# Softmax maxima of one batch: the first of three bf16 parts stays on VectorE, the other two are made on GpSimd

### What is the reference?

```python
def _L1_xattn_ref(query, key, value, Wq, bq, Wk, bk, Wv, bv, Wo, bo):
    ...
    scores = jnp.einsum('bhqd,bhkd->bhqk', Q, K) / jnp.sqrt(jnp.asarray(HEAD_DIM, dtype=jnp.float32))
    attn = jax.nn.softmax(scores, axis=-1)
    out = jnp.einsum('bhqk,bhkd->bhqd', attn, V)
    out = out.transpose(0, 2, 1, 3).reshape(b, -1, D_MODEL)
    return out @ Wo + bo
```

### What was edited?

VectorE no longer copies the turned maxima from PSUM to SBUF. It casts the first bf16 part straight from PSUM and subtracts that part from PSUM into a buffer of fp32 rests, two operations in place of six; the two buffers alternate by batch. These two operations stand behind the first maximum of the next batch (for the last batch, behind its own last maximum). GpSimd casts the second part from the rest, subtracts it and casts the third part. `to_tokens` waits for VectorE's subtraction (`am_rest`) in place of the third part, and the DMAs wait for the part that they carry, each on a semaphore of its own.

```diff
--- before.py
+++ after.py
@@ -1470,6 +1470,8 @@
         as_ps = sem("as_ps")
         as_used = sem("as_used")
         am_ps = sem("am_ps")
+        am_rest = sem("am_rest")
+        am_mid = sem("am_mid")
         am_parts = sem("am_parts")
         am_row = [sem("am_row0"), sem("am_row1")]
         at_ps = sem("at_ps")
@@ -1630,7 +1632,7 @@
                 e.wait_ge(ao_sb, b + 1)
                 if b or f:
                     e.wait_ge(ah_sb, 2 * b + f)
-                e.wait_ge(am_parts, 3 * min(b + 2 + f, NB))
+                e.wait_ge(am_rest, min(b + 2 + f, NB))
                 for g in range(4):
                     m = e.transpose(ps[:, 6, g * P:(g + 1) * P], Ox[:, g * S + f * P:g * S + (f + 1) * P], K("ident"))
                 m.then_inc(ac_ps, 1)
@@ -1722,6 +1724,13 @@
                     e.wait_ge(pq_step, 2 * (b - 1) + c + 1)
                 split_queries(e, b, qp_ok[1], wait_rest)
             e.tensor_tensor(xb[:, :, :], xN[:, :, :], abr[:, 1:2, :].broadcast_to([P, NT, D]), ALU.add).then_inc(pq_step, 1)
+            for b in range(NB):
+                e.wait_ge(am_rest, b + 1)
+                e.tensor_copy(mb[:, b % 2, 1, :], mt[:, b % 2, :]).then_inc(am_mid, 1)
+                e.wait_ge(am_mid, 2 * b + 1)
+                e.tensor_tensor(mt[:, b % 2, :], mt[:, b % 2, :], mb[:, b % 2, 1, :], ALU.subtract).then_inc(am_mid, 1)
+                e.wait_ge(am_mid, 2 * b + 2)
+                e.tensor_copy(mb[:, b % 2, 2, :], mt[:, b % 2, :]).then_inc(am_parts, 1)
 
         def dve_softmax(e):
             e.wait_ge(ld_l1, 16 * N_L1)
@@ -1745,17 +1754,12 @@
                 e.tensor_reduce(mS[:, b % 2, c:c + 2], ps[:, SBANK[s % 3], :].rearrange("p (f k) -> p f k", f=HALVES),
                                 AX.X, ALU.max, negate=True).then_inc(as_used, 1)
 
-            def parts_of_max(b):
+            def first_part_of_max(b):
                 e.wait_ge(am_ps, b + 1)
                 if b >= 2:
                     e.wait_ge(am_row[b % 2], 96 * (b // 2))
-                o = mb[:, b % 2]
-                done(e.tensor_copy(mt[:, 0, :], ps[0:32, 6, 0:P]))
-                for i in range(3):
-                    e.tensor_copy(o[:, i, :], mt[:, min(i, 1), :]).then_inc(am_parts, 1)
-                    if i < 2:
-                        e.wait_ge(am_parts, 3 * b + i + 1)
-                        done(e.tensor_tensor(mt[:, 1, :], mt[:, i, :], o[:, i, :], ALU.subtract))
+                done(e.tensor_copy(mb[:, b % 2, 0, :], ps[0:32, 6, 0:P]))
+                e.tensor_tensor(mt[:, b % 2, :], ps[0:32, 6, 0:P], mb[:, b % 2, 0, :], ALU.subtract).then_inc(am_rest, 1)
 
             def normalise(b, f):
                 e.wait_ge(ac_ps, 2 * b + f + 1)
@@ -1767,11 +1771,13 @@
             for b in range(NB):
                 for r in range(NSJ):
                     maxima(b * NSJ + r)
+                    if r == 0 and b:
+                        first_part_of_max(b - 1)
                     if r == 2 and b >= 3:
                         normalise(b - 3, 1)
                     if r == NSJ - 2 and b >= 2:
                         normalise(b - 2, 0)
-                parts_of_max(b)
+            first_part_of_max(NB - 1)
             for b, f in ((NB - 3, 1), (NB - 2, 0), (NB - 2, 1), (NB - 1, 0), (NB - 1, 1)):
                 normalise(b, f)
             e.wait_ge(pq_step, 2 * (NB - 1) + 1)
@@ -1804,8 +1810,8 @@
                                     qp[64 * i:64 * i + 64, c, b * S:(b + 1) * S]).then_inc(slot_ld[b], 16)
 
         def load_max(e, b, sides):
-            for c in range(3):
-                e.wait_ge(am_parts, 3 * b + c + 1)
+            for c, (ready, count) in enumerate(((am_rest, b + 1), (am_mid, 2 * b + 1), (am_parts, b + 1))):
+                e.wait_ge(ready, count)
                 for i in sides:
                     row = 64 * i + NR + c
                     e.dma_start(Qt[b][row:row + 1, :, :].rearrange("o h (f t) -> o (h f) t", f=2),
```

### Where does the old version spend its time?

The page is one execution under the profiler, slowest core; times in us unless marked ns, Lnnn a source line. Parts: engine busy times, 40 slices in busy tenths (PEclk is TensorE's granted clock), DMA queues, the critical chain, the costliest instruction groups (busy, mean ns, idle before and its releaser), DMA issues.

```text
span 472.5 us, 8226 instructions
## 1 busy us (share of the span) xinstructions
PE 336.2 (71%) x3084; PEld 200.6 (42%) x3084; DVE 256.7 (54%) x830; ACT 152.4 (32%) x275; POOL 109.6 (23%) x139
## 2 busy tenths in 40 slices
PE   1950066647799381797488939798777779999992
PEld 0440044445587150486155636322223354444461
DVE  2489744377558962264475776988881164000005
ACT  4699011101354012253031011216677534211220
POOL 1039999000000006777900000800000000000000
PEclk9995555557599675799589968857999989999997
DMA  8998400050000101620420000210000000000001
GB/s 152 239 187 209 107 18 19 18 182 1 0 2 0 79 1 39 153 69 17 123 56 1 2 1 0 57 36 13 2 2 4 1 0 2 0 0 0 1 0 44
DMA packets 33494, 21.74 MB, mean 46 GB/s; under 512 B 7703, under 2 KB 30879, under 8 KB 33456
## 3 DMA queue, kind: packets, MB, share of 16 engines
q1 hardware_dynamic: 31024, 19.62, 17.4%
q0 software_dynamic: 928, 1.06, 0.8%
q10 hardware_dynamic: 1504, 0.55, 0.6%
HBM read 15.65 MB, written 4.60 MB: 43 GB/s over the span
## 4 chain that ended last, share of the span: by engine, by line
PE 56%; DVE 26%; issue 5%; DMA 4%; POOL 4%; ACT 3%; SPq 1%; DVEq 0%; POOLq 0%; ACTq 0%
PE ps L1866 12%; PE ps L356 4%; PE ps L1582 4%; PE ps L1623 3%; DVE work L410 3%; PE ps L579 3%; DVE mS L1745 3%; PE ps L375 2%; POOL y_tok L1029 2%; DVE S L560 2%; DVE ps L417 2%; PE ps L1259 2%; PE ps L609 2%; PE ps L915 2%; PE ps L598 2%
## 5 line engine op out<-in xcount | busy, mean ns | idle before, releaser
L356 PE MATMUL ps<-cb 128*128 128x256 bf16 (+1 forms) x165 | 37.0, 377 | 39.3 <-DMA xs_scr<-xNe,pos 12.0
L1866 PE MATMUL ps<-work,arena 128*128 128x512 f32 x128 | 55.1, 592 | 0.0
L356 PEld LDWEIGHTS ps<-cb 128*128 128x128 bf16 x165 | 18.7, 117 | 57.5 <-issue 18.7
L1745 DVE TENSOR_REDUCE mS<-ps 128x2 f32<-128x512 f32 x64 | 40.2, 680 | 4.3 <-PE ps L1582 4.1
L1692 ACT ACTIVATE work<-ps 128x512 f32<-128x512 f32 x64 | 35.9, 597 | 20.1 <-PE ps L1610 19.2
L1866 PEld LDWEIGHTS ps<-work,arena 128*128 128x128 f32 x128 | 24.3, 190 | 30.6 <-issue 30.6
L349 DVE TENSOR_TENSOR zN<-ps,xNe 128x512 f32<-128x512 f32 x4 | 2.8, 692 | 63.3 <-PE ps L1873 59.7
L384 ACT COPY xT<-ps 128x512 f32<-128x512 f32 x10 | 5.9, 585 | 78.1 <-PE ps L375 78.1
L1024 POOL DMA_INDIRECT xs_scr<-xNe,pos x8 | 7.9, 987 | 98.3 <-DVE pos L1133 96.2
L1890 ACT ACTIVATE work<-ps,fsc 128x512 f32<-128x512 f32 x16 | 10.3, 687 | 45.9 <-PE ps L1866 45.9
L591 PE MATMUL ps<-cst,zN 32*128 32x32 f32 x64 | 5.2, 406 | 27.7 <-ACT work L490 27.7
(11 more groups left out here) (302 smaller groups left out, 750.0 us busy)
## 6 DMA issues: line engine op xcount, KB each, us to landing
w<-in_w SPq DMA_DIRECT2D x1, 1792.0 KB, 17.6
w<-in_w SPq DMA_DIRECT2D x2, 896.0 KB, 9.9
xs_scr<-zero SPq DMA_DIRECT2D x1, 1354.5 KB, 14.2
arena<-xs_scr SPq DMA_DIRECT2D x3, 451.5 KB, 4.9
arena<-in_h1T SPq DMA_DIRECT2D x1, 1024.0 KB, 5.7
arena<-in_h2T SPq DMA_DIRECT2D x1, 1024.0 KB, 7.8
work<-in_b SPq DMA_DIRECT2D x1, 896.0 KB, 4.4
k_scr<-work SPq DMA_DIRECT2D x8, 96.0 KB
```

Of the source, the lines that this page charges most:

```text
L356: e.matmul(ps[:, bank, 0:cols], ident_bf, cb[:, P:P + cols], start=True, stop=True)
L1745: e.tensor_reduce(mS[:, b % 2, c:c + 2], ps[:, SBANK[s % 3], :].rearrange("p (f k) -> p f k", f=HALVES), AX.X, ALU.max, negate=True).then_ ...
L1866: i = e.matmul(ps[:, j % 8, :], wt[:, k, m * P:(m + 1) * P], src[:, blk, k, :], start=(k == 0), stop=(k == 3))
```

### How long did it take before?

| | |
|---|---|
| time, median of 3 runs | 474.75 us (473.38 to 475.79) |
| time of the profiled execution, and its span | 474.31 us, 472.5 us |
| TensorE busy, granted clock | 336.2 us (71%), 0.818 of full speed |
| VectorE busy | 256.7 us (54%) |
| ScalarE busy | 152.4 us (32%) |
| GpSimd busy | 109.6 us (23%) |
| share of the chain that ended last: TensorE, VectorE | 56%, 26% |
| the 64 maxima (L1745) | 40.2 us busy, 680 ns each |

### Faster or slower?

About level: a run takes 0.43% less time than it did.

| | before | after |
|---|---|---|
| time, median of 20 runs each | 473.35 us (470.86 to 476.72) | 471.50 us (468.41 to 474.37) |
| ratio after to before | | 0.9957, 95% interval 0.9938 to 0.9975 |
| profiled execution, time and span | 474.31 us, 472.5 us | 471.09 us, 469.2 us |
| VectorE busy, instructions | 256.7 us, 830 | 255.0 us, 814 |
| GpSimd busy, instructions | 109.6 us, 139 | 113.5 us, 151 |

The kernel became faster by 0.43%, with an interval of 0.25 to 0.62%: about 2.0 us. The two profiled spans differ by 3.3 us, but not all of that is the change.

The account below looks back on a forecast made before the run. TensorE and VectorE were taken to bind the softmax in turns, with the splitting of maxima on the path. Gains of 0.9, 1.1 and 1.1 us made 3.1, less a little for moved waits: 471.8 us, between 470.4 and 474.0.

Parts of the forecast that it names:

- likeliest class of the prediction: Whole kernel: faster by over 0.5%, chance 0.64; within 0.5% had 0.31 and slower 0.05.
- First hand-over: After the first batch's maxima are turned: no gain, as TensorE is held by its four filler matmuls, 1.91 us.
- Second hand-over: From the second batch's turned maxima to the next maximum: 0.9 us gained, 1.58 less 0.6, a little lost to TensorE's mix.
- Third and fourth: Transposes waiting at these batches: 1.1 us each, from 0.59 idle plus part of the maxima, and from 1.79 less 0.6.
- The six row loads: DMA issues after the split: 3.66 us anyway, GpSimd's three operations under 2.0 us, so the last part is ready about in time.
- The strongest way to a slower kernel: GpSimd's parts some 3 us late, rows land late, three batches each wait about 1.5 us more than won: about 477 us.

### Why was the prediction right about the way and the place, and too large in size?

**What was forecast and what came.** The prediction was a kernel about 3.0 us faster, at 471.8 us, as VectorE's splitting of the maxima leaves the path at three of four hand-overs (the places where a batch's maxima have been turned by TensorE, are split and loaded, and the next batch begins). The kernel came out faster by 0.43% (interval 0.25 to 0.62%), about 2.0 us, at 471.50 us against 473.35 us. The cause was right. That the forecast time lies 0.3 us from the measured one is luck: it was counted from a median of three runs, 474.75 us, and twenty runs gave 473.35 us, 1.4 us less, while the gain came out about 1 us smaller than forecast. The likeliest class of the prediction, faster by over 0.5%, was not met: the gain by the ratio lies within 0.5%, which had been given a chance of 0.31.

**Main cause.** VectorE's six dependent operations between two batches held up the next batch's maxima and the transposes of mixed output. With two operations in their place, behind the next batch's first maximum, the stretches between the turning transposes of the maxima became 0.73 us (second to third batch) and 0.77 us (third to fourth) shorter, and 0.30 us came at the end: 1.80 us of the 49.29 us that lay between the second turning transpose and the last copy of mixed output. Where the parts were made twice in the kernel before, the stretch from third to fourth turn, at the full clock throughout, became 1.38 us longer: that work lay on the path. (The whole kernel took 485.83 us then, as TensorE's clock fell as well.)

**Which half of the change did it.** With the split alone, VectorE's two operations left where the six had been, the third and fourth hand-over gained 0.77 and 0.66 us, as much as they ever did; the kernel was faster by 0.32% (interval 0.05 to 0.59%). With the order alone, six operations on VectorE behind the next maximum, the second hand-over gained 0.73 us and the others at most 0.07 us; no gain showed in the time (ratio 1.000, interval 0.9972 to 1.0028). At the third and fourth it is the transposes that wait for the parts, and the order of the maxima did not bring these sooner.

**First hand-over: nothing forecast, nothing won.** TensorE works through four filler matmuls there. That held: from the turn to the first and to the second pair of scores behind the fillers it took 2.04 and 2.90 us before, 2.03 and 2.89 us after. But there was little to spare. When VectorE made the parts twice, TensorE stood idle for 1.15 us there, and up to the second turn it took 1.1 us more than in the kernels in which the clock came back about as late (16.59 against 15.48 us).

**Second hand-over: 0.9 us forecast, 0.7 to 1.1 us measured.** The stretch behind it fell from 14.31 to 13.58 us in the trace of the change. With the same code at this place and TensorE's clock back at its full rate 0.8 us sooner it was 13.23 us, and with three row loads in place of six, and the clock back 0.7 us sooner, 13.25 us.

**Third and fourth: 1.1 us each forecast, 0.77 and 0.66 us measured.** These terms were the mis-sized ones, with 0.30 us at the fourth in the trace of the change itself and 0.66 us where its rows were not late. The forecast took VectorE's saved time for TensorE's. At the fourth, VectorE was done at 351.34 us, but TensorE was mixing until about 351.9 and took up the transposes only there: 1.10 us after VectorE took up the turned maxima, not 0.6. At the third likewise the transposes ran straight behind a mix. Past some 0.7 us TensorE's own order is the limit.

**The six row loads: forecast to be in time, and they were not.** The prediction set GpSimd's time against the queue's and found the third part ready when the queue came to it. That was right: GpSimd took 1.12 us for its three operations, far less than the queue for its loads. What it left out is the end of that path. The maxima still go through six loads, while the logits that need them now come sooner. In the trace of the change the queue needed 4.64 us at the fourth batch, and TensorE stood idle for 0.72 us ahead of the logits; before, the queue had needed 4.52 us there and no logits waited for it. With three loads in place of six the queue needed 1.73 us, that gap was gone, and the stretch to the stage's end became 0.36 us shorter. In another trace, with six loads at the third batch, a late load there made that stretch 0.70 us longer than with the same code and no wait (14.33 against 13.63 us). With the split alone, a late load at the second batch went with a stretch 1.2 us longer (14.42 against 13.25 us), but there the old order of VectorE's work may hold a part. With three loads in all three batches none was waited for, and the time was 0.65% below before (interval 0.35 to 0.95%); that the time itself is better than with six loads is not shown, as the two intervals overlap. So a part of the gain that was forecast, 0.4 to 0.7 us in two profiled executions, became a new wait. The late loads, 2.1 to 3.3 us from issue to landing where 1.6 to 1.8 us were usual, each overlapped a transfer of 16 KB on the DMA queue that the profile calls "instruction". Late loads were there before the change too (up to 2.9 us at the fourth batch), but nothing waited for them. Which batch such a transfer meets differed from kernel to kernel, and whether it is the cause stays open. The strongest way to a slower kernel had named late rows, but through a slow GpSimd, and at 1.5 us a batch; it was the queue and single late arrivals, one of weight in a profiled execution.

**The clock.** In the profiled executions TensorE's granted clock fell to half at 9.7 to 11.3 us of the stage, ahead of the place where the change first acts, and came back at 31.7 us before and 34.4 us after. It came back at 31.8 us with the order alone and at 33.6 to 34.3 us in the other variants, the one with the parts made twice on VectorE among them. The two in which it fell last, at 11.3 us, came back by 31.8; the five in which it fell at 9.7 to 10.5 us came back from 33.6 on. The stretch from first to second turn went with it: 15.05 and 15.08 us where it came back by 31.8, 15.47 and 15.48 us where it came back from 33.6 on (16.59 us with the parts made twice). That is 0.4 us against the change in its one trace, and some 0.3 us of the next stretch comes on top (13.58 us, against 13.23 and 13.25 us where the clock came back 0.7 to 0.8 us sooner). Whether the change has a part in when the clock comes back stays open: the fall that precedes it, at least, does not follow from the change.

The stretches in which the clock comes back, of the kernel before and then of the kernel after (busy us of TensorE, its weight load, VectorE, ScalarE and GpSimd, granted clock, DMA share, GB/s):

```profile
322.24:323.24 1.00, 1.00 (x12) 0.34 (x12) 0.26 (x1) 0.23 (x1) 0.00 (x0) 0.50 0.00 0
323.24:324.24 1.00, 1.00 (x16) 0.31 (x8) 0.43 (x1) 0.37 (x1) 0.00 (x0) 0.65 0.00 0
```

```profile
323.60:324.60 1.00, 0.94 (x9) 0.36 (x12) 0.92 (x3) 0.69 (x2) 0.28 (x1) 0.50 0.00 0
324.60:325.60 1.00, 1.00 (x16) 0.27 (x12) 0.89 (x3) 0.33 (x2) 0.69 (x2) 0.82 0.02 4
```

### What carries over to other kernels?

A chain of small dependent operations on one engine between two phases costs its whole length only up to the point where the next engine has work of its own; count a gain by the start of the instruction that waits, with what stands ahead of it on its own engine. When a phase is moved up, follow its data through the last transfer: the slack of a DMA that was in time before is spent first, and here, at one batch, three larger loads in place of six removed a new wait of 0.36 us. A small change is better read by stretches between fixed instructions than by two spans: here the spans differed by 3.3 us, the stage by 1.4 us.

### What did the runs show of the hardware?

- A subtraction of 32x128 fp32 took GpSimd 0.42 us and VectorE 0.28 us; a cast to bf16 0.28 against 0.21 us. The Trainium skill, "GPSIMD Engine Reference", section 4.1, puts elementwise work with two inputs at about twice VectorE's time and with one input near line rate. At this size the trace shows less than that for two inputs, a ratio of 1.5, and 1.3 for one.
- VectorE's cast straight from PSUM took 0.28 us and its subtraction from PSUM 0.28 us, as long as the copy that they replace: work on PSUM needed no copy to SBUF ahead of it.
- Row loads of 4 KB took 1.7 us from issue to landing in the middle, but single ones up to 3.3 us, and single issues held the queue for 1.56 us in place of 0.59. Three loads of two rows each were issued in 1.73 us. Each load of more than 1.8 us and each issue of more than 1 us overlapped a transfer of 16 KB on the DMA queue that the profile calls "instruction" (in the trace of the change it began at 352.40 us, and the issue of 1.56 us at 352.54 us).
- An idle time of 2.00 us of TensorE, in a stretch in which it was busy for 1.79 of 4 us, was followed by half the granted clock, 1.2 in place of 2.4 GHz, for some 20 us; a hand-over that took VectorE 1.4 us longer cost 8.4 us up to the end of the stage (29.02 against 20.58 us). The clock came back at other times in kernels with the same TensorE work ahead of it. The Trainium skill, "TensorE: Matmul & The Clock Gate", Part 1, says that the number of matmuls at the slow clock at a kernel's start differs from run to run of the same kernel. The seven traces here show a spread too, 31.7 to 34.4 us of the stage, but in the middle of seven different kernels; two traces of one kernel are not among the runs.
